# Score matmuls of a head pair split over the two halves of TensorE's rows, in a fused cross-attention and FFN kernel

**Trace summary.** How to read it: one execution, slowest core, us unless ns; L and a number is a source line. 1 busy time by engine, 2 the same in 40 slices (tenths; PEclk the granted TensorE clock), 3 DMA queues, 4 the chain that set the end, 5 groups by cost and what they waited for, 6 DMA issues and landing times.

```text
span 565.2 us, 7433 instructions
## 1 busy us (share of the span) xinstructions
PE 445.3 (79%) x2096; PEld 279.9 (50%) x2096; DVE 339.3 (60%) x931; ACT 283.1 (50%) x529; POOL 125.9 (22%) x146
## 2 busy tenths in 40 slices
PE   2517868899879589997879499996899589979746
PEld 1314443355466455665466355664367446645524
DVE  5894336538966446659956366659955385555342
ACT  3214334526646257728554266638474277456333
POOL 5442000101622201404422201314411202211210
PEclk9855688788879879999889779999889789979958
DMA  6022405010502405110504205201405113100101
GB/s 230 1 53 59 157 25 113 9 43 2 113 3 77 141 2 114 43 44 1 112 0 138 80 1 113 87 1 24 90 0 168 50 41 73 39 3 3 37 0 38
DMA packets 18611, 32.89 MB, mean 58 GB/s; under 512 B 2416, under 2 KB 8944, under 8 KB 18184
## 3 DMA queue, kind: packets, MB, share of 16 engines
q1 hardware_dynamic: 16736, 27.15, 18.4%
q0 software_dynamic: 1040, 3.67, 2.0%
q10 hardware_dynamic: 816, 1.84, 0.9%
HBM read 7.40 MB, written 4.19 MB: 21 GB/s over the span
## 4 chain that ended last, share of the span: by engine, by line
PE 55%; DVE 19%; DMA 10%; ACT 9%; issue 5%; SPq 0%; ACTq 0%; POOL 0%; DVEq 0%; POOLq 0%
PE ps_w L292 9%; DMA xq<-ct 8%; PE ps_b L366 7%; PE ps_w L437 6%; PE ps_o L402 5%; PE ps_o L399 5%; PE ps_a L387 4%; PE ps_w L347 3%; PE ps_w L301 3%; ACT e L638 3%; PE ps_w L303 3%; PE ps_w L302 3%; DVE nmax L906 2%; PE ps_w L332 2%; PE ps_a L391 2%
## 5 line engine op out<-in xcount | busy, mean ns | idle before, releaser
L906 DVE TENSOR_REDUCE nmax<-ps_b 128x2 f32<-128x308 f32 x256 | 110.3, 471 | 96.8 <-PE ps_b L366 92.5
L638 ACT ACTIVATE e<-ps_a 128x512 f32<-128x512 f32 x160 | 84.8, 608 | 36.8 <-PE ps_a L387 31.6
L366 PE MATMUL ps_b<-kb,xq 98*128 98x308 f32 x256 | 86.9, 402 | 11.3 <-DVE nmax L906 8.1
L387 PE MATMUL ps_a<-xq,kb 102*128 102x512 f32 x128 | 50.3, 476 | 39.1 <-DMA xq<-ct 29.7
L366 PEld LDWEIGHTS ps_b<-kb,xq 98*128 98x128 f32 x256 | 49.0, 204 | 52.6 <-DVE nmax L906 33.4
L387 PEld LDWEIGHTS ps_a<-xq,kb 102*128 102x128 f32 x128 | 24.1, 206 | 56.0 <-issue 23.9
L642 ACT ACTIVATE osb<-ps_o 128x512 f32<-128x512 f32 x32 | 19.1, 598 | 59.4 <-PE ps_o L402 59.4
L1139 POOL TENSOR_TENSOR qh<-xd,ot 128x1024 fp32r<-128x1024 f32 x7 | 16.5, 2350 | 130.0 <-ACT ot L686 130.0
L1106 POOL TENSOR_TENSOR nm<-mv,minus_one 128x4 f32<-128x4 f32 x17 | 3.4, 197 | 178.1 <-DVE mv L823 178.1
L437 PE MATMUL ps_w<-xk,w 128*128 128x512 f32 x64 | 37.9, 726 | 5.6 <-DVE xk L947 3.0
L292 PE MATMUL ps_w<-w,x1t 128*128 128x256 f32 x128 | 38.5, 456 | 3.8 <-DVE vr L866 3.4
(11 more groups left out here) (136 smaller groups left out, 900.5 us busy)
## 6 DMA issues: line engine op xcount, KB each, us to landing
xq<-qh SPq DMA_DIRECT2D x64, 128.0 KB, 2.4
x_in<-x SPq DMA_DIRECT2D x9, 512.0 KB, 3.5
xq<-ql SPq DMA_DIRECT2D x32, 128.0 KB, 2.4
kb<-kb SPq DMA_DIRECT2D x4, 1020.0 KB
out<-rt POOLq DMA_DIRECT2D x7, 512.0 KB, 3.6
kr<-kr SPq DMA_DIRECT2D x4, 408.0 KB
w<-weights ACTq DMA_DIRECT2D x1, 1024.0 KB, 9.8
xq<-ct SPq DMA_DIRECT2D x64, 8.0 KB
```

Source lines behind the costliest of these rows:

```text
L366: pe.matmul(ps_b[:, u % 2, 0:2 * M].rearrange("p (a m) -> p a m", a=2), xq[0:ROW_MAX, par, g, P * j:P * j + P], kb[0:ROW_MAX, par, g, :, 0:M],
L387: done = pe.matmul(ps_a[:, n % 3, :], kb[0:ROWS, par, h // 2, h % 2, 0:M0], xq[0:ROWS, par, h // 2, :], start=True, stop=True)
L638: nc.scalar.activation(e[:, n % 10, :], ps_a[:, n % 3, :], ACT.Exp).then_inc(e_ready, 1)
L906: dve.tensor_reduce(nmax[:, u // 2, 2 * (u % 2):2 * (u % 2) + 2], ps_b[:, u % 2, 0:2 * M].rearrange("p (a m) -> p a m", a=2), AX_X, ALU.ma ...
```

**Old kernel.**

| what | before |
|---|---|
| time, median of 3 | 561.96 us (557.68 to 565.83) |
| the profiled execution | span 565.2 us |
| TensorE matmul (PE) busy | 445.3 us, 79%, x2096 |
| TensorE weight load (PEld) busy | 279.9 us, 50%, x2096 |
| VectorE (DVE) busy | 339.3 us, 60%, x931 |
| ScalarE (ACT) busy | 283.1 us, 50%, x529 |
| GpSimd (POOL) busy | 125.9 us, 22%, x146 |
| DMA issue xq<-qh | x64, 128.0 KB each, 2.4 us to landing |
| DMA issue xq<-ql | x32, 128.0 KB each, 2.4 us to landing |
| DMA issue kb<-kb | x4, 1020.0 KB each |
| DMA issue kr<-kr | x4, 408.0 KB each |
| DMA issue xq<-ct | x64, 8.0 KB each |

**Task.**

```python
x = x + _L0_xattn_ref(_layernorm(x, axis=-1), ctx_1024, Wq, Wk, Wv, Wp, bp, ln_g, ln_b)
x = x + _L0_ffn_ref(_layernorm(x, axis=-1), W_r, W_k, W_v, mu_r, mu_k)

# _L0_xattn_ref(x1, x2, ...)
q = (x1 @ Wq.T).reshape(B, N, H, D).transpose(0, 2, 1, 3)     # k, v from x2 likewise
q = _layernorm(q, ln_g, ln_b)
k = _layernorm(k, ln_g, ln_b)
q = q * SCALE                                                 # 8 / 16
attn = jax.nn.softmax(jnp.einsum('bhnd,bhmd->bhnm', q, k), axis=-1)
out = jnp.einsum('bhnm,bhmd->bhnd', attn, v)
return out.transpose(0, 2, 1, 3).reshape(B, N, C) @ Wp.T + bp

# _L0_ffn_ref, with x_prev = x shifted by one row
xr = mu_r * x + (1.0 - mu_r) * x_prev
xk = mu_k * x + (1.0 - mu_k) * x_prev
return sigmoid(xr @ W_r.T) * (square(relu(xk @ W_k.T)) @ W_v.T)
```

**Modification.**

`xq`, `kb`, `ks` and `ksr` get a new layout of rows: the first head of a pair has its 52 rows at row 0, the second at row 64. `kb` loses its axis over the two heads and is half as long. A score unit becomes the same head of two pairs, as two matmuls of 50 rows and 154 columns instead of one of 98 rows and 308 columns; the matmul of the second pass has 52 rows instead of 102. The key transposes of a batch fall from 20 to 12, their copies likewise. Each 32-partition transfer of the queries becomes two of 16 partitions, and the transfer of the maxima of a pair two of half the size. The two buffers of `xq` are set to one whole.

```diff
...
-ROW_HI, ROW_HI2, ROW_LO, ROW_ONE, ROW_MAX, ROWS = 0, 32, 64, 96, 98, 102
+HALF = P // 2
+ROW_HI, ROW_HI2, ROW_ONE, ROW_LO, ROW_MAX, ROW_END = 0, D, 2 * D, 2 * D + 2, 3 * D + 2, 3 * D + 4
+ROWS = HALF + ROW_END
...
-        kb = sb("kb", [P, 2, G, 2, KPAD], F32R)
+        kb = sb("kb", [P, 2, G, KPAD], F32R)
         kr = sb("kr", [P, 2, G, P], F32R)
...
         vr = sb("vr", [P, 2, GROUPS, P])
-        ks = sb("ks", [P, G, 2, ROWS])
+        ks = sb("ks", [P, G, ROWS])
         ksr = sb("ksr", [P, GROUPS, ROWS])
...
             "kp_ready kf_copied v_copied k0_steps pk_steps k_products k_scaled k_steps ks_ready")
-        kt_ready, kt_copied, keys_odd = sems("kt_ready kt_copied keys_odd")
+        kt_ready, kt_copied, keys_odd, ones_set = sems("kt_ready kt_copied keys_odd ones_set")
...
         EXPS = 5 * GROUPS
+        KEY_TILES = 3
...
                     for r in range(4):
-                        sp.dma_start(xq[row:row + 32, par, r:G:4, :].bitcast(F32),
-                                     src[32 * r:32 * r + 32, :, :]).then_inc(stacked, 16)
+                        for a in range(2):
+                            sp.dma_start(xq[HALF * a + row:HALF * a + row + D, par, r:G:4, :].bitcast(F32),
+                                         src[32 * r + D * a:32 * r + D * a + D, :, :]).then_inc(stacked, 16)
...
                 for g in range(2):
-                    sp.dma_start(xq[ROW_MAX:ROWS, par, 2 * gr + g, :].bitcast(F32),
-                                 ct[4 * g:4 * g + 4, :]).then_inc(max_placed[g], 16)
+                    for a in range(2):
+                        sp.dma_start(xq[HALF * a + ROW_MAX:HALF * a + ROW_END, par, 2 * gr + g, :].bitcast(F32),
+                                     ct[4 * g + 2 * a:4 * g + 2 * a + 2, :]).then_inc(max_placed[g], 16)
...
             load_context(0)
+            sp.wait_ge(ones_set, 1)
+            sp.wait_ge(zeroed, ZEROED)
             stack_queries(0, 0)
...
                     for h in range(4):
-                        source = ks[:, 2 * n + h // 2, h % 2, :] if n < 4 else ksr[:, h, :]
+                        source = ks[:, 4 * n + h, :] if n < 2 else ksr[:, h, :]
                         done = pe.transpose(ps_w[0:ROWS, n % 2, P * h:P * h + P], source, ident)
                     done.then_inc(kt_ready, 1)
-                    reader[n % 2] = [(kt_copied, 5 * b + n + 1)]
+                    reader[n % 2] = [(kt_copied, KEY_TILES * b + n + 1)]
...
                         if gr == 0:
-                            pe.wait_ge(stacked, 16 * 12 * (t + 1))
+                            pe.wait_ge(stacked, 16 * 24 * (t + 1))
                             if par == 0:
-                                pe.wait_ge(kt_copied, 5 * (b + 1))
+                                pe.wait_ge(kt_copied, KEY_TILES * (b + 1))
                             else:
...
                         pe.wait_ge(b_read, UNITS * m + u - 1)
-                    j, g = u // 2, 2 * gr + u % 2
-                    pe.matmul(ps_b[:, u % 2, 0:2 * M].rearrange("p (a m) -> p a m", a=2),
-                              xq[0:ROW_MAX, par, g, P * j:P * j + P], kb[0:ROW_MAX, par, g, :, 0:M],
-                              start=True, stop=True).then_inc(b_ready, 1)
+                    j, a = u // 2, u % 2
+                    half = slice(HALF * a, HALF * a + ROW_MAX)
+                    for g in range(2):
+                        done = pe.matmul(ps_b[:, a, M * g:M * g + M], xq[half, par, 2 * gr + g, P * j:P * j + P],
+                                         kb[half, par, 2 * gr + g, 0:M], start=True, stop=True)
+                    done.then_inc(b_ready, 1)
...
                     if k in (0, 2):
-                        pe.wait_ge(max_placed[k // 2], 16 * (GROUPS * t + gr + 1))
+                        pe.wait_ge(max_placed[k // 2], 32 * (GROUPS * t + gr + 1))
...
                         h = 4 * gr + k
-                        done = pe.matmul(ps_a[:, n % 3, :], kb[0:ROWS, par, h // 2, h % 2, 0:M0],
-                                         xq[0:ROWS, par, h // 2, :], start=True, stop=True)
+                        half = slice(HALF * (h % 2), HALF * (h % 2) + ROW_END)
+                        done = pe.matmul(ps_a[:, n % 3, :], kb[half, par, h // 2, 0:M0],
+                                         xq[half, par, h // 2, :], start=True, stop=True)
                     else:
...
                 if prepare and par == 1:
-                    keys_transposed(b, 0, 4)
+                    keys_transposed(b, 0, KEY_TILES - 1)
                 if finish:
...
             q_transposed(0)
-            keys_transposed(0, 0, 4)
+            keys_transposed(0, 0, KEY_TILES - 1)
             score_units(0, 0, 0, 0, 0, UNITS - 1)
...
                     wait(act, a_ready, EXPS * (2 * b - 1))
-                for n in range(first, min(last + 1, 4)):
-                    act.wait_ge(kt_ready, 5 * b + n + 1)
-                    g = 2 * n
-                    nc.scalar.activation(kb[0:ROWS, 0, g:g + 2, :, 0:M0].rearrange("p g j m -> p (g j) m"),
+                for n in range(first, min(last + 1, 2)):
+                    act.wait_ge(kt_ready, KEY_TILES * b + n + 1)
+                    g = 4 * n
+                    nc.scalar.activation(kb[0:ROWS, 0, g:g + 4, 0:M0],
                                          ps_w[0:ROWS, n % 2, :].rearrange("p (h m) -> p h m", m=P),
                                          ACT.Copy).then_inc(kt_copied, 1)
-                if last == 4:
-                    act.wait_ge(kt_ready, 5 * b + 5)
+                if last == KEY_TILES - 1:
+                    act.wait_ge(kt_ready, KEY_TILES * (b + 1))
                     rest_keys = ps_w[0:ROWS, 0, :].rearrange("p (a k m) -> p a k m", k=4, m=SLOT)
-                    nc.scalar.activation(kb[0:ROWS, 0, :, :, M0:M].rearrange("p g j m -> p (g j) m"),
-                                         ps_w[0:ROWS, 0, :].rearrange("p (h m) -> p h m", m=SLOT)[:, :, 0:M1],
-                                         ACT.Copy)
+                    for a in range(2):
+                        half = slice(HALF * a, HALF * a + ROW_END)
+                        nc.scalar.activation(kb[half, 0, :, M0:M],
+                                             ps_w[half, 0, :].rearrange("p (g j m) -> p g j m", j=2, m=SLOT)[:, :, a, 0:M1],
+                                             ACT.Copy)
                     for odd in range(2):
...
                 for placed in max_placed:
-                    wait(act, placed, 16 * m)
+                    wait(act, placed, 32 * m)
                 act.wait_ge(ct_ready, m + 1)
...
                 if prepare and par == 1:
-                    keys_stacked(b, 0, 4)
+                    keys_stacked(b, 0, KEY_TILES - 1)
                 if finish:
...
             nc.scalar.activation(wv_high[:, :, :], w[:, :, FV, :], ACT.Copy).then_inc(w_high, 1)
-            keys_stacked(0, 0, 4)
+            keys_stacked(0, 0, KEY_TILES - 1)
             norm1(1, 1)
...
                 for j in range(2):
-                    parts.append((j, ks[:, :, j, :], *(ap[:, 0:H].rearrange("p (g j) n -> p g j n", j=2)[:, :, j, :]
+                    parts.append((j, ks[:, :, :], *(ap[:, 0:H].rearrange("p (g j) n -> p g j n", j=2)[:, :, j, :]
                                                        for ap in (kh, const))))
...
                 for j, place, key, const_ in parts:
-                    for row in (ROW_HI + D * j, ROW_LO + D * j):
+                    for row in (HALF * j + ROW_HI, HALF * j + ROW_LO):
                         dve.tensor_copy(place[:, :, row:row + D].bitcast(F32R), key)
-                    last = dve.tensor_copy(place[:, :, ROW_ONE:ROW_ONE + 1].bitcast(F32R), const_)
+                    one = HALF * j + ROW_ONE
+                    last = dve.tensor_copy(place[:, :, one:one + 1].bitcast(F32R), const_)
                 steps.then(last)
                 for j, place, key, const_ in parts:
-                    high, low = ROW_HI + D * j, ROW_HI2 + D * j
+                    high, low, one = HALF * j + ROW_HI, HALF * j + ROW_HI2, HALF * j + ROW_ONE
                     dve.tensor_tensor(place[:, :, low:low + D].bitcast(F32R), key, place[:, :, high:high + D],
                                       ALU.subtract)
-                    last = dve.tensor_tensor(place[:, :, ROW_ONE + 1:ROW_ONE + 2].bitcast(F32R), const_,
-                                             place[:, :, ROW_ONE:ROW_ONE + 1], ALU.subtract)
+                    last = dve.tensor_tensor(place[:, :, one + 1:one + 2].bitcast(F32R), const_,
+                                             place[:, :, one:one + 1], ALU.subtract)
                 last.then_inc(ks_ready, 1)
...
                     dve.wait_ge(b_ready, UNITS * m + u + 1)
-                    dve.tensor_reduce(nmax[:, u // 2, 2 * (u % 2):2 * (u % 2) + 2],
+                    dve.tensor_reduce(nmax[:, u // 2, u % 2:4:2],
```

(12 more changed lines are left out.)

**Forecast.** TensorE was taken to bound the kernel, with 55% of the chain of waits. Score units +46 us, key transposes -7 and key copy -8 summed to +31: 593 us, 80% range 545 to 628.

**After the run.** Slower: a run takes 11.5% more time than it did.

The kernel after takes 623.71 us (median of 4, 621.23 to 628.08) beside 562.22 us for the one before: ratio 1.1146, 95% interval 1.1081 to 1.1211. It is slower by 11%, 61.5 us. The profiled execution spans 620.8 us. Some executions run over 1.5% longer than the fastest of their kernel at a lower granted clock; the ratios here leave them out, the medians in us hold them.

A forecast was written before the change was run, and what follows sets the result against it.

The forecast's parts named there:

- the sum behind it: Whole kernel: score units +46 us, key transposes -7, key copy -8, stacking transfers at no cost; together +31 us, giving 593.
- The 24 stacking transfers carry the same bytes and have some us of slack: Transfers that stack the queries: same bytes and some us of slack, so no us were added to the sum for them.
- The score units, predicted at 0.44 us each and +46 us: TensorE: two matmuls of 0.22 us a unit, 0.30 more, 77 us over 256 units; about 0.6 reaches the end, +46 us.
- The load of 0.20 us was taken for the pace: Score matmuls on TensorE: a 204 ns weight load outlasts half a unit's streaming and sets the pace unless the halves overlap.
- The transposes, taken as two records each: Key transposes on TensorE: twelve records in 2.53 us, two a transpose, so 0.42 us each, 3.4 us a batch.
- the nearest narrow matmul: Full-float32 transposes of 128 columns, eight records of four in 1.00 us, 0.25 each; used to price a score matmul at 0.22.
- the 13 us put on the key transposes: TensorE: 8 of 20 key transposes a batch removed, 3.4 us a batch, 13 us in all before other work moves up.
- the -7 of the sum: Removed key transposes: of 13 us in all, half or so counts once other work moves up, -7 us.
- The counterfactual, halves that overlap and end near 540 us: Both score passes: row halves work simultaneously, units cost nothing extra, second pass returns 5 to 10 us; faster by over 2%: 0.20.
- Keys and key copy, -15 us: Fewer key transposes, -7 us; key copy from 1020 KB to 580, -2 us for each of four batches, -8.

**Why the prediction was wrong.**

The kernel became 11% slower, and the main cause is the number of transfers on SyncE's queue, not the matmuls. With the 12 transfers a block that stack the queries put back in place of 24, the changed kernel falls from 623.7 to 597.2 us, and with two transfers in place of four for each placing of the maxima as well, to 576.2. So 47 of the 61.5 us come with the number of transfers, which carry no more bytes than before.

- **The forecast called it slower, 593 us (545 to 628).** The direction was right and the time lies in the range, but the sum behind it came to +31 us, half of the measured 61.5, and most of it stood on the wrong engine. That the range held the result is luck: the largest cost was put at nothing.
- **"The 24 stacking transfers carry the same bytes and have some us of slack": this step failed.** It priced the transfers by bytes. The queue's own timeline gives 0.64 us from issue to issue, for 64 KB as for 128, so 12 more are 7.7 us a block; the slack was never read from a row. After the change 12% of the chain of waits are these issues. With the stacking doubled alone in the old kernel, it took 591.4 us instead of 560.3. That is 31 us, about half of 7.7 in each of 8 blocks: the score matmuls waited for the last of these transfers 4 times, 22.1 us in all.
- **The doubled placing of the maxima was not priced at all.** Four transfers instead of two for each of 32 groups, each 0.6 us on the queue, stand between ScalarE's copy of the maxima and the attention. They are worth 21 us in the changed kernel (597.2 to 576.2), and some 2% in the old one on top of the stacking.
- **The score units, predicted at 0.44 us each and +46 us: the mechanism was there, the size was not.** The load of 0.20 us was taken for the pace. Four half-row matmuls, two units, took 0.39 us together, 0.19 to 0.20 a unit, so the loads are hidden for about half their length. With the units cut in two alone, the old kernel took 572.3 instead of 564.9 us: +7.5.
- **The transposes, taken as two records each, were misread.** The profile has one record for each: 80 for the 80 key transposes, 128 for the 128 of the two normalised inputs. Eight in 1.00 us are 0.125 us each and not 0.25, so the nearest narrow matmul pointed well below 0.22 us; twelve in 2.53 us are 0.21 us each and not 0.42, which halves the 13 us put on the key transposes and makes the -7 of the sum about -3.
- **The term that was missing on TensorE is what computing in 64 of the 128 rows does.** With all score matmuls over 116 rows, the same kernel fell from 576.2 to 556.7 us, or by 3.8%, 22 us, by its ratio to the old kernel measured beside it. Each time the order goes to halves and back costs 0.15 us where TensorE is the limit, but in the stretches in which both kernels kept the full clock this came to only 1.3 us. Most of the difference, 23.6 of 24.9 us between the profiled executions, lies where the clock was low: it was 0.862 to 0.877 with halves and 0.903 to 0.916 without.
- **The counterfactual, halves that overlap and end near 540 us, did not come.** In the first pass four half-row matmuls took 0.39 us where four over all rows took 0.41. They come two in one half, then two in the other, so a strict alternation was not tried. In the second pass two heads did start 4 ns apart, but the time between the full matmuls around three of them was 2.58 us against 2.52.
- **Keys and key copy, -15 us, are not refuted.** The kernel with the old numbers of transfers and no halves is 1.4% faster than before, the old one with cut units 1.4% slower: 2.8% lie between them, 16 us. This is by subtraction, and the granted clock of the first was higher too (0.903 to 0.916, against 0.888 to 0.900); no run took the keys alone.

By ratios, the steps back from the changed kernel are 1.048 for the stacking (1.1146 over 1.0639), 1.038 for the placing and 1.039 for the halves. What stays is the 1.014 of the cut units and a remainder of 0.972, which is what makes the product come out and was measured by no run. All of these hold their effect on TensorE's clock. In one place of the kernel after, behind 7 us in which TensorE was busy for 3.25, it ran 8 us at the 1.2 GHz level, and over the profiled executions the mean granted clock fell from 0.878 to 0.830; with the stacking doubled alone in the old kernel it fell as well, from 0.889 to 0.909 down to 0.866 to 0.879. How much of the 61.5 us the clock carries was not separated, since no run changed it alone.

**What to carry to other kernels.**

Price a change of transfers by their number on the queue that issues them, with the time that one occupies in that queue's timeline, and only then by bytes; and ask what stands behind them on the same queue. The Trainium skill, "DMA: Bandwidth & Descriptors", section "Rules for kernel authors", says that spreading transfers over several issuing engines does not add bandwidth and only saves the sequencer's issue time. That time is what bounded here (17% of the chain), but moving half of the transfers to another engine was not tried.

Before small matmuls are put in part of the array's rows, count how often the fixed order goes back to full matmuls, at 0.15 us each here, and compare the granted clock as well: here most of the cost stood where it was low. Grouping the half-row matmuls would make fewer returns, which was not tried. Before an agreement of a price times a count with a total is believed (here 19 and 22 us), compare the two executions stretch by stretch. And count the records of an operation against its calls before a time is divided by them.

**What the runs showed of the hardware.**

- Transfers of 4, 64 and 128 KB each held SyncE's sequencer for 0.56 to 0.60 us in the median, and were 0.61 to 0.64 us apart from issue to issue. The time to landing of the stacking ones did not change either (2.4 us before, 2.3 and 2.4 after).
- A float32r matmul of 154 columns ran at 0.10 us in rows of four (0.41 us), behind loads of 0.20 us each, where one of 308 columns took 0.14: half the columns cost 0.7 of the time.
- Score matmuls in halves of the rows, two in one and two in the other, gave next to no gain (0.39 against 0.41 us for four), and going to halves and back cost 0.12 to 0.15 us.
- With the same work in half of the rows TensorE had less clock: 0.862 to 0.877 against 0.903 to 0.916. It fell to the 1.2 GHz level even behind 12 us in which the engine was busy for 11.55.
- A stretch of 7 us with TensorE busy for 3.25 was followed by 8 us at a granted clock of 0.50. A wait of a few us may thus cost more behind it than it is long; no run shows the two apart.
